# One fused transformer block: loads, key weights, one multiplication and the order of stages changed

### Which function is being tuned?

```python
def _L0_attn_ref(x, Wq, Wkv, Wo):          # 16 heads of 64, one key and value head
    q = x @ Wq
    k, v = jnp.split(x @ Wkv, 2, axis=-1)
    ...
    q = apply_rope(pos, q) * scale
    k = apply_rope(pos, k)
    sim = jnp.where(causal, neg, jnp.einsum('bhid,bjd->bhij', q, k))
    attn = jax.nn.softmax(sim - jnp.max(sim, axis=-1, keepdims=True), axis=-1)
    out = jnp.einsum('bhij,bjd->bhid', attn, v)
    ...
    return out @ Wo

def _L0_ffn_ref(x, gate_w, expert_w, expert_b):   # 8 experts, the best 2 weighted
    probs = jax.nn.softmax(xt @ gate_w.T, axis=-1)
    routing_weights, selected = jax.lax.top_k(probs, TOP_K)
    ...
    for e in range(E):
        out = out + (xt @ expert_w[e].T + expert_b[e]) * comb[:, e:e + 1]
    ...

mod = (_silu(L0_c) @ L0_wmod).reshape(L0_c.shape[0], 6, 1, -1)
sa, ca, ga, sb, cb, gb = ...               # gates ga, gb kept at least 0.25 in size
h = _layernorm(x) * (1 + ca) + sa
x = x + ga * _L0_attn_ref(h, L0_attn_Wq, L0_attn_Wkv, L0_attn_Wo)
h = _layernorm(x) * (1 + cb) + sb
x = x + gb * _L0_ffn_ref(h, L0_ffn_gate_w, L0_ffn_expert_w, L0_ffn_expert_b)
```

### What was edited?

Four things change. The rotary rows of the third tile (tile 2) are issued before the six later tiles of x, no longer at the stage of the first table. The key and value weights come in one transfer, and ScalarE makes the doubled and turned key weights with three copies. The product of the raw attention output with the spread reciprocals is one multiplication per part, not two. The list ORDER is another from ("unit", 11, 1) on, and so are the buffers of the last stages in HOMES; of the list a piece from the middle and one from the end are shown.

```diff
-    ("unit", 11, 1), ("max", 7, 1), ("unit", 11, 2), ("max", 7, 2), ("wo", 4), ("norm1T", 5), ("mT", 6, 0, 2),
-    ("router", 1), ("pv", 10), ("pv", 11), ("max", 7, 3), ("max", 7, 4), ("cast", 8), ("top", 1, 0), ("unit", 12, 0),
-    ("top", 1, 1), ("top", 1, 2), ("top", 1, 3), ("max", 7, 5), ("top", 1, 4), ("unit", 12, 1), ("top", 1, 5),
-    ("max", 7, 6), ("top", 1, 6), ("unit", 12, 2), ("top", 1, 7), ("unit", 12, 3), ("max", 7, 7), ("sums", 5, 0, 2),
-    ("combT", 1), ("q", 4, 1), ("mT", 7, 0, 2), ("rope", 4, 1), ("tab", 5), ("pv", 12), ("bias", 1), ("rT", 5, 0, 2),
...
+    ("router", 1), ("max", 7, 1), ("unit", 11, 1), ("unit", 11, 2), ("max", 7, 2), ("max", 7, 3), ("wo", 4),
+    ("norm1T", 5), ("mT", 6, 0, 2), ("pv", 10), ("top", 1, 0), ("pv", 11), ("cast", 8), ("max", 7, 4), ("unit", 12, 0),
+    ("top", 1, 1), ("top", 1, 2), ("top", 1, 3), ("max", 7, 5), ("top", 1, 4), ("unit", 12, 1), ("max", 7, 6),
+    ("top", 1, 5), ("unit", 12, 2), ("unit", 12, 3), ("top", 1, 6), ("top", 1, 7), ("max", 7, 7), ("sums", 5, 0, 2),
...
-    ("rT", 14, 0, 2), ("sums", 15, 0, 1), ("combT", 6), ("unit", 31, 2), ("unit", 31, 3), ("unit", 31, 4),
-    ("unit", 31, 5), ("rT", 15, 0, 1), ("unit", 31, 6), ("wo", 14), ("unit", 31, 7), ("expert", 6, 0), ("pv", 31),
-    ("pv_more", 31, 1), ("stats2", 7), ("sums", 15, 1, 2), ("bias", 6), ("mix", 6, 0, 0, 8), ("norm2", 7),
-    ("norm2T", 7), ("rT", 15, 1, 2), ("router", 7), ("top", 7, 0), ("top", 7, 1), ("top", 7, 2), ("top", 7, 3),
-    ("top", 7, 4), ("pv_more", 31, 2), ("top", 7, 5), ("pv_more", 31, 3), ("top", 7, 6), ("top", 7, 7), ("combT", 7),
-    ("take", 15), ("wo", 15), ("bias", 7), ("wo_more", 15), ("expert", 6, 1), ("expert", 7, 0), ("stats2", 8),
...
+    ("unit", 31, 2), ("top", 6, 7), ("sums", 15, 0, 1), ("combT", 6), ("rT", 15, 0, 1), ("unit", 31, 3),
+    ("unit", 31, 4), ("unit", 31, 5), ("unit", 31, 6), ("wo", 14), ("unit", 31, 7), ("expert", 6, 0), ("stats2", 7),
+    ("pv", 31), ("pv_more", 31, 1), ("norm2", 7), ("bias", 6), ("sums", 15, 1, 2), ("mix", 6, 0, 0, 8),
+    ("pv_more", 31, 2), ("norm2T", 7), ("router", 7), ("top", 7, 0), ("top", 7, 1), ("top", 7, 2), ("top", 7, 3),
+    ("top", 7, 4), ("top", 7, 5), ("pv_more", 31, 3), ("rT", 15, 1, 2), ("top", 7, 6), ("top", 7, 7), ("combT", 7),
+    ("take", 15), ("wo", 15), ("bias", 7), ("wo_more", 15), ("expert", 6, 1), ("stats2", 8), ("mix", 6, 1, 0, 8),
...
-HOMES = {("sums", 15, 1, 2): 2, ("norm2T", 7): 1, ("rT", 15, 1, 2): 2, ("router", 7): 1, ("wo", 15): 1,
-         ("combT", 7): 3, ("bias", 7): 0, ("expert", 6, 1): 2, ("expert", 7, 0): 1, ("norm2T", 8): 3,
-         ("router", 8): 0, ("expert", 7, 1): 3, ("combT", 8): 0, ("bias", 8): 2}
+HOMES = {("sums", 15, 1, 2): 2, ("norm2T", 7): 2, ("rT", 15, 1, 2): 2, ("router", 7): 2, ("wo", 15): 3,
+         ("combT", 7): 0, ("bias", 7): 2, ("expert", 6, 1): 0, ("expert", 7, 0): 1, ("norm2T", 8): 3,
+         ("router", 8): 0, ("expert", 7, 1): 3, ("combT", 8): 0, ("bias", 8): 1}
...
         wk_sb = sb("wk_sb", [DIM, 2, 2, DH])
-        wv_sb = sb("wv_sb", [DIM, DH])
+        wkv_sb = sb("wkv_sb", [DIM, 2 * DH])
...
             sp.dma_start(wmod_sb[:, 2 * DIM:6 * DIM], wmod[:, 2 * DIM:6 * DIM]).then_inc(loaded["mod1"], 16)
+            table_rows(2)
...
                     feed(*stage[1:])
-                elif stage[0] == "tab" and stage[1] + 2 < TILES:
+                elif stage[0] == "tab" and 3 <= stage[1] + 2 < TILES:
...
                     if t == 0:
-                        pe.wait_ge(loaded["wkv"], 64)
+                        pe.wait_ge(wk_ready, 1)
...
-                                                wv_sb[:], start=True, stop=True)
+                                                wkv_sb[:, DH:2 * DH], start=True, stop=True)
...
             nc.scalar.activation(warm[:], minus_half[:], ACT.Exp)
+            act.dma_start(wkv_sb[:], wkv).then_inc(loaded["wkv"], 16)
             act.wait_ge(loaded["c"], 16)
             nc.scalar.activation(silu[:, 0, :], c_sb[:], ACT.Exp, scale=-1.0).then_inc(silu_exp, 1)
-            keys = wkv[:, 0:DH]
-            act.dma_start(wk_sb[:, 0], keys.unsqueeze(1).to_broadcast([DIM, 2, DH])).then_inc(loaded["wkv"], 16)
+
+
+            act.wait_ge(loaded["wkv"], 16)
+            nc.scalar.copy(wk_sb[:, 0], wkv_sb[:, 0:DH].unsqueeze(1).to_broadcast([DIM, 2, DH]))
             for half in range(2):
-                act.dma_start(wk_sb[:, 1, :, half * HALF:(half + 1) * HALF],
-                              keys[:, (1 - half) * HALF:(2 - half) * HALF].unsqueeze(1).to_broadcast([DIM, 2, HALF]))\
-                    .then_inc(loaded["wkv"], 16)
-            act.dma_start(wv_sb[:], wkv[:, DH:2 * DH]).then_inc(loaded["wkv"], 16)
+                last = nc.scalar.copy(wk_sb[:, 1, :, half * HALF:(half + 1) * HALF],
+                                      wkv_sb[:, (1 - half) * HALF:(2 - half) * HALF].unsqueeze(1).to_broadcast([DIM, 2, HALF]))
+            last.then_inc(wk_ready, 1)
...
                     dve.wait_ge(recips_in, 32 * (p + 1 - FIRST_SPREAD))
                     for g in range(2):
                         wait_taken(dve, ("pv", 2 * p + g))
-                        last = nc.vector.tensor_tensor(
-                            oT[:, p % 2, 4 * g:4 * g + 4, :].rearrange("p n t -> p (n t)"),
-                            o_raw[:, p % 2, 4 * g:4 * g + 4, :].rearrange("p n t -> p (n t)"),
-                            oT[:, p % 2, 4 * g:4 * g + 4, :].rearrange("p n t -> p (n t)"), ALU.mult)
-                    last.then_inc(scaled, 1)
+                    nc.vector.tensor_tensor(oT[:, p % 2].rearrange("p n t -> p (n t)"),
+                                            o_raw[:, p % 2].rearrange("p n t -> p (n t)"),
+                                            oT[:, p % 2].rearrange("p n t -> p (n t)"), ALU.mult).then_inc(scaled, 1)
...
```

More of the change, by code:

```diff
@@ L172 @@
-    ("unit", 27, 2), ("max", 15, 2), ("unit", 27, 3), ("max", 15, 3), ("unit", 27, 4), ("max", 15, 4), ("unit", 27, 5),
[L173 to L181, removed]
@@ L182 @@
-    ("expert", 5, 1), ("router", 6), ("top", 6, 0), ("top", 6, 1), ("top", 6, 2), ("top", 6, 3), ("top", 6, 4),
-    ("top", 6, 5), ("pv", 30), ("unit", 31, 0), ("unit", 31, 1), ("mix", 5, 1, 0, 8), ("top", 6, 6), ("top", 6, 7),
-    ("rT", 14, 0, 2), ("sums", 15, 0, 1), ("combT", 6), ("unit", 31, 2), ("unit", 31, 3), ("unit", 31, 4),
-    ("unit", 31, 5), ("rT", 15, 0, 1), ("unit", 31, 6), ("wo", 14), ("unit", 31, 7), ("expert", 6, 0), ("pv", 31),
-    ("pv_more", 31, 1), ("stats2", 7), ("sums", 15, 1, 2), ("bias", 6), ("mix", 6, 0, 0, 8), ("norm2", 7),
@@ L192 @@
-    ("top", 8, 5), ("top", 8, 6), ("top", 8, 7), ("mix", 7, 0, 6, 7), ("combT", 8), ("mix", 7, 0, 7, 8),
+    ("router", 1), ("max", 7, 1), ("unit", 11, 1), ("unit", 11, 2), ("max", 7, 2), ("max", 7, 3), ("wo", 4),
+    ("norm1T", 5), ("mT", 6, 0, 2), ("pv", 10), ("top", 1, 0), ("pv", 11), ("cast", 8), ("max", 7, 4), ("unit", 12, 0),
+    ("top", 1, 1), ("top", 1, 2), ("top", 1, 3), ("max", 7, 5), ("top", 1, 4), ("unit", 12, 1), ("max", 7, 6),
+    ("top", 1, 5), ("unit", 12, 2), ("unit", 12, 3), ("top", 1, 6), ("top", 1, 7), ("max", 7, 7), ("sums", 5, 0, 2),
@@ new lines @@
+    ("combT", 1), ("q", 4, 1), ("mT", 7, 0, 2), ("tab", 5), ("pv", 12), ("rope", 4, 1), ("bias", 1), ("rT", 5, 0, 2),
+    ("unit", 13, 0), ("max", 8, 0), ("unit", 13, 1), ("max", 8, 1), ("unit", 13, 2), ("max", 8, 2), ("max", 8, 3),
+    ("unit", 13, 3), ("max", 8, 4), ("expert", 1, 0), ("mix", 1, 0, 0, 8), ("cast", 9), ("wo", 5), ("kv", 5),
+    ("pv", 13), ("stats2", 2), ("unit", 14, 0), ("max", 8, 5), ("stats1", 6), ("unit", 14, 1), ("max", 8, 6),
+    ("unit", 14, 2), ("norm2", 2), ("max", 8, 7), ("unit", 14, 3), ("max", 8, 8), ("sums", 6, 0, 2), ("norm2T", 2),
@@ new lines @@
+    ("expert", 1, 1), ("mix", 1, 1, 0, 8), ("q", 5, 0), ("rope", 5, 0), ("unit", 15, 0), ("unit", 15, 1), ("max", 8, 9),
+    ("max", 9, 0), ("norm1", 6), ("max", 9, 1), ("unit", 15, 2), ("rT", 6, 0, 2), ("pv", 14), ("unit", 15, 3),
+    ("max", 9, 2), ("max", 9, 3), ("wo", 6), ("max", 9, 4), ("norm1T", 6), ("mT", 8, 0, 2), ("cast", 10), ("router", 2),
+    ("pv", 15), ("unit", 16, 0), ("top", 2, 0), ("max", 9, 5), ("top", 2, 1), ("unit", 16, 1), ("max", 9, 6),
+    ("top", 2, 2), ("tab", 6), ("top", 2, 3), ("unit", 16, 2), ("max", 9, 7), ("unit", 16, 3), ("top", 2, 4),
@@ new lines @@
+    ("max", 9, 8), ("top", 2, 5), ("unit", 16, 4), ("top", 2, 6), ("top", 2, 7), ("max", 9, 9), ("max", 10, 0),
+    ("sums", 7, 0, 2), ("combT", 2), ("q", 5, 1), ("rope", 5, 1), ("pv", 16), ("bias", 2), ("mT", 9, 0, 2),
+    ("unit", 17, 0), ("rT", 7, 0, 2), ("unit", 17, 1), ("unit", 17, 2), ("max", 10, 1), ("unit", 17, 3), ("max", 10, 2),
+    ("max", 10, 3), ("unit", 17, 4), ("max", 10, 4), ("wo", 7), ("stats2", 3), ("expert", 2, 0), ("kv", 6),
+    ("mix", 2, 0, 0, 8), ("max", 10, 5), ("cast", 11), ("pv", 17), ("max", 10, 6), ("unit", 18, 0), ("unit", 18, 1),
@@ new lines @@
```

(40 more changed lines are left out.)

8 lines of the change are left out of this document (6 added, 2 removed).

### What did one profiled run look like?

One profiled execution on the slowest core, in us unless ns is written; L12 is line 12 of the kernel. 1 busy time (PEld: TensorE's weight loads), 2 busy tenths in 40 slices (PEclk: granted clock), 3 DMA queues, 4 the chain that ended last, 5 costly groups with the idle time before them and its releaser, 6 DMA issues. The chain is left out here.

```text
span 536.7 us, 9542 instructions
## 1 busy us (share of the span) xinstructions
PE 516.2 (96%) x3667; PEld 287.0 (53%) x3667; DVE 369.5 (69%) x656; ACT 223.8 (42%) x328; POOL 364.5 (68%) x259
## 2 busy tenths in 40 slices
PE   8899999999999988899999999999999999999995
...
DVE  4588678788586887767857858677676573626447
...
PEclk9899999999999999989999999999999999999978
DMA  6712122020102210300302102003002001010000
...
DMA packets 28988, 19.72 MB, mean 37 GB/s; under 512 B 15496, under 2 KB 22544, under 8 KB 28944
## 3 DMA queue, kind: packets, MB, share of 16 engines
...
## 5 line engine op out<-in xcount | busy, mean ns | idle before, releaser
L1336 POOL TENSOR_TENSOR P_sum<-P_sum,P 128x1024 f32<-128x1024 f32 x74 | 177.0, 2391 | 10.3
L862 ACT ACTIVATE P<-X 128x1024 f32<-128x1024 f32 x144 | 146.3, 1021 | 68.0 <-PE X L539 66.8
L995 DVE TENSOR_REDUCE max_part<-X 128x2 f32<-128x1024 f32 (+3 forms) x108 | 126.1, 1183 | 48.0 <-PE X L603 30.1
L539 PE MATMUL X<-qT,kT 64*128 64x512 f32 x576 | 150.5, 600 | 0.0
L561 PE MATMUL X<-P,v_sb 128*64 128x512 f32 x560 | 129.1, 608 | 0.1
L585 PE MATMUL X<-k_r,q_r 64*128 64x512 f32 (+3 forms) x384 | 103.9, 582 | 3.7 <-DVE max_part L995 2.8
L1326 POOL TENSOR_SCALAR_AFFINE_SELECT P<-P 128x1024 f32<-128x1024 f32 x28 | 30.6, 1093 | 73.8 <-ACT P L862 73.8
L561 PEld LDWEIGHTS X<-P,v_sb 128*64 128x64 f32 x560 | 38.4, 139 | 71.5 <-issue 68.5
L941 ACT COPY o_raw<-X 128x512 f32<-128x512 f32 x32 | 18.6, 585 | 137.5 <-PE X L561 137.5
L1333 POOL TENSOR_TENSOR P_sum<-P 128x1024 f32<-128x1024 f32 x28 | 66.3, 2370 | 13.2 <-ACT P L862 11.9
L532 PE MATMUL X<-shift,ones_r 64*128 64x512 f32 x288 | 70.7, 485 | 2.6 <-DVE shift L1124 1.3
(11 more groups left out here) (130 smaller groups left out, 532.4 us busy)
## 6 DMA issues: line engine op xcount, KB each, us to landing
...
```

What stands on the lines that cost most here:

```text
L539: last = nc.tensor.matmul(to[:, e * BANK:(e + 1) * BANK], kT[rows, b, kb * T:(kb + 1) * T], qT[rows, j % 2, b, :, 2 * g:2 * g + 2, :], sta ...
L862: nc.scalar.activation(P[u % RING][:], X[AT["unit", G, i][0]][:], ACT.Exp, scale=SCALE).then_inc(probs, 1)
L995: nc.vector.tensor_reduce(max_part[:, int(c0 > 0), :, i0:i1], chunks, AX.X, ALU.max)\
L1336: nc.gpsimd.tensor_tensor(total, total, P[u % RING][:], ALU.add).then_inc(summed, 1)
```

### How long did it take before?

| | before |
|---|---|
| time, median of 3 runs | 536.33 us (536.14 to 536.91) |
| the profiled execution's own time | 538.47 us |
| its span | 536.7 us |
| TensorE (PE) busy | 516.2 us, 96% |
| VectorE (DVE) busy | 369.5 us, 69% |
| GpSimd (POOL) busy | 364.5 us, 68% |
| ScalarE (ACT) busy | 223.8 us, 42% |
| mean granted clock of TensorE | 0.982 |

### Faster or slower?

Run time went down by 1.6%.

| | before | after |
|---|---|---|
| time, median (beside each other) | 536.24 us (531.83 to 536.91, 4 runs) | 526.15 us (524.78 to 530.02, 4 runs) |
| ratio after to before, 95% interval | | 0.9844 (0.9804 to 0.9883) |
| span of the profiled execution | 536.7 us | 525.0 us |
| TensorE busy | 516.2 us | 508.5 us |
| TensorE not busy | 20.5 us | 16.5 us |

The change makes the kernel 1.6% faster. Of the 11.7 us between the two spans, 4.0 us are idle time of TensorE and 7.7 us are busy time, though the number of products is the same (3667). The busy time is that of a higher clock. The mean granted clock says how much a low clock took: 536.7 x (1 - 0.982) is 9.7 us before, 525.0 x (1 - 0.999) is 0.5 us after. Three slow stretches make 7.9 of the 9.7 us (3.2 at 22 us, 1.7 at 230 us, 3.0 at 514 us); most of the rest lies behind 530 us, where TensorE has next to nothing to do.

A forecast was written before the change was run, and what follows sets the result against it. TensorE was taken as the bound, busy 516.2 of 536.7 us. Start (up to 6.3), middle (6.2) and end (4) gave 16.5 us, cut to 7.3: 529.0 us, range 524.0 to 535.0.

The forecast's parts named there:

- the middle: Parts 6 and 7: one multiplication meeting a GpSimd addition once, the new order, and restored clock; up to 6.2 us.
- the low clock that it counted: Clock below 2.4 GHz after three waits: 3.2 us in the start, 1.7 in the middle, 3.0 at the end.
- The start: Waits for value weights (1.03 us) and third tile's rows (2.03), plus 3.2 us of slow clock, go; up to 6.3 us.
- The multiplication: Middle, part 6: two multiplications take 4.81 us beside GpSimd's additions, TensorE waits 1.7; one should meet an addition once.
- the discount: Whole kernel: idle time reappears at VectorE results and clock may fall elsewhere, so a little under half counts, 7.3 us.
- the new order moves units and maxima around it: Middle: reordering around the single multiplication, where part 7's pair delays maxima and TensorE stands 2.77 us; no separate size.
- The sum of 16.5 us: Whole kernel: full gain of start, middle and end, up to 6.3, 6.2 and 4 us, before the cut.
- its way to slower: Reordering brings two new waits like the 2.77 us one, each with slow clock: cost 12 us, about 541 us; slower 0.09.
- The tail: End: products of the last group ahead of a transpose remove a 0.97 us wait and 3.0 us of slow clock; up to 4 us.

### Why was the prediction right in direction and short in size?

The prediction was 529.0 us with a range of 524 to 535; 526.15 us were measured, so the range held and the gain of 10.1 us was put at 7.3. Two of the sources that it named are there, the loads and the single multiplication. Its third, the new order, gained nothing in the middle, and the low clock that it counted was in part that of one execution.

**The main cause.** Two things make the gain: the early loads, and the single multiplication with the spread reciprocals. Against a kernel before of about 536 us, with the loads alone the kernel took 530.1 us (ratio 0.9925, 0.99 to 0.995), with the single multiplication alone 532.0 us (0.9913, 0.9879 to 0.9947), with both and the old order 526.3 us (0.9796, 0.9734 to 0.9858), and with the new order too 526.15 us (0.9844, 0.9804 to 0.9883). The two ratios alone multiply to 0.984, inside the interval of both together, so nothing speaks against the two gains adding up. The profiles show the same without the spread of the times. From the last exponential that comes ahead of any change of the order (the first of part 5's second group, "group 11") to the very last one, the kernel before takes 372.3 us, with the early loads alone 370.7, with the single multiplication 366.7 whether the loads are early or not, and with the whole change 369.5. The first point itself comes 5.5 us earlier in the changed kernel.

**The start.** The prediction said that two waits of 1.03 and 2.03 us go and with them a stretch of low clock, up to 6.3 us. The mechanism was right and the size nearly: 5.5 us of lead at the last point up to which both lists agree, and 4.7 to 5.6 us in the four other profiles with both loads. Most of it is the rows of the third tile: issued early alone, they gave a lead of 3.7 us at that point and 530.7 us (0.9903, 0.987 to 0.9937); the one transfer of the weights adds 1.1 to 1.9 us of lead and could not be told apart in the times. That the clock falls because TensorE stands still is borne out by one profile: with filler products in the wait, and the rows as late as ever, the granted clock was 1.00 (2.4 GHz) over 22 to 28.5 us in place of 0.50 (1.2 GHz). The time of that kernel (0.9984, 0.9941 to 1.0027) did not confirm that it pays in most executions, so how much of the start's gain is clock stays open.

**The multiplication.** The prediction said that one multiplication meets GpSimd's addition once where two meet it twice. This is what happens for part 6. Free of GpSimd, a pair of the kernel before takes 1.28 us; beside the additions it took 4.81 us for part 6, and one multiplication takes 2.59. Only the pairs of parts 6 and 7 were held up so long (4.81 and 4.12 us); the seven later pairs took 1.28 to 1.76 us. For part 7 the single multiplication took 1.90 us with the old order, where the pair took 4.12: it begins ahead of the addition, and no second half comes behind it. In the timeline of the kernel before: GpSimd's addition, one of the halves of part 7 beside it, and a late pair with GpSimd idle:

```profile
224.75 2.52 POOL L1333 TENSOR_TENSOR P_sum<-P 128x1024 f32<-128x1024 f32 x1 [0.24 <-ACT P L862]
...
224.97 2.84 DVE L1142 TENSOR_TENSOR oT<-o_raw,oT 128x512 f32<-128x512 f32 x1
...
490.05 1.28 DVE L1142 TENSOR_TENSOR oT<-o_raw,oT 128x512 f32<-128x512 f32 x2
```

The half starts at 224.97 us, just behind the addition (224.75), and ends at 227.81, 0.54 us after the addition's end at 227.27. It waits the addition out and then does its work of about 0.6 us (a half alone takes 0.68 us). The Trainium skill, page "SBUF — State Buffer", section "Who interferes with whom", says that a VectorE instruction with two SBUF inputs contends with a GpSimd instruction that reads SBUF, that the ports which the two share are locked exclusively, and that the order of issue decides who blocks. The traces agree: the half that came second ended 0.54 us behind the addition, and the maxima, which have no SBUF input (they read PSUM), take 1.2 us each beside the same additions. The two stalls of TensorE that this removes, 1.75 and 2.77 us, returned (1.76 and 2.77 us) when the two multiplications were put back in the kernel with the old order, and with them 3.9 us at the first exponential of part 9. The other 1.6 us between 372.3 and 366.7 us are the low clock that the kernel before had behind its stall of 2.77 us.

**The step that failed** is the middle and the discount: "the new order moves units and maxima around it" was counted as part of a middle worth 6.2 us, and everything was then cut to a little under half, because idle time reappears and "a clock kept up here may fall elsewhere". The middle gave 2.8 us in the profile, 372.3 less 369.5. The loads and the multiplication gave nothing back that the discount could stand for: with the loads alone and the old order the lead was 4.8 us at group 11 and still 4.8 us at the first exponential of group 15, before the multiplication of part 6. In the changed kernel it fell from 5.5 to 4.9 us there, and that is the order's doing: the way between these two points took 53.7 us in all three profiles with the new middle and 53.1 us in all seven with the old one. What the discount did cover was not foreseen. The sum of 16.5 us held 7.9 us of low clock read from one profile, with a mean clock of 0.982; the median execution of the kernel before has 0.990, which is some 4 us less to be gained. That the cut came out near the measured gain is luck in part.

And the order does not help the middle. With the new order alone both stalls stayed (1.75 and 2.77 us), and in the changed kernel there is a stall of 3.05 us of another kind. It is one of the two new waits that the prediction named as its way to slower, without the slow clock behind it (the clock was 1.00 over 222 to 230 us). There VectorE comes to the multiplication of part 7 earlier, stands 2.92 us until the reciprocals have come back from HBM at 218.09 us, and by then GpSimd's addition has begun at 217.51; the multiplication takes 2.86 us in place of 1.90, and the maxima behind it are late. With the old middle and the new tail the profiled span was 522.4 us, against 525.0. This 2.6 us rests on one profile of each; the medians, 525.6 and 526.15 us, don't tell them apart. In the changed kernel's profile the way of the reciprocals through HBM also took 2.0 us longer than in others. Its DMA queue has the write and the read for part 7 3.6 us apart:

```profile
208.77 0.33 SPq L493 DMA_DIRECT2D recip_rows<-recips  x1
...
212.35 1.28 SPq L498 DMA_DIRECT2D oT<-recip_rows  x2
```

With the new order alone it was 3.0 us, and 1.6 us in the eight other profiles, one of them with the new middle. With 1.6 us the reciprocals would have come at about 216.1 us, ahead of the addition. So the stall is in part an affair of that execution, and whether the order brings the long way is open.

**The tail.** The prediction took 4 us from a wait of 0.97 us and the low clock behind it. From the last exponential to the end the profile of before has 33.0 us, but that execution had the clock at 0.50 for 6 us there. Five other profiles with the old tail have 29.8, 29.9, 29.8, 31.5 and 31.5 us, all with the same 1.0 us wait; in the last two the clock fell behind it, in the first three it did not. The four profiles with the new tail all have 29.6. The wait is gone in them, but others have come (one of 0.7 us for the last reciprocals, a second one of 0.6 us), and TensorE stands 6.8 to 6.9 us in the tail in place of 7.2. So with the clock whole the new order saves 0.2 to 0.3 us, and on average over these profiles 1.3 us (30.9 less 29.6) with the slow stretches counted. With the order alone the ratio was 0.995 (0.9905 to 0.9995), which agrees in size. On top of loads and multiplication no gain of the order could be measured. The profiles suggest why: with the single multiplication and the early loads its middle is 2.8 us longer (369.5 against 366.7), and its tail 1.9 us shorter (29.6 against 31.5), where the old order had the slow stretch. How often each of the two comes in unprofiled executions stays open; the median clocks, 0.998 with the new order and 0.993 with the old, four executions each, go the same way.
